# Embedding table 24 of the odd tiles read from SBUF columns by ScalarE; indices spread by TensorE

### Which function is being tuned?

```python
# dense (2048, 13), emb_indices (26, 2048), emb_tables (26, 6250, 128), Wp (479, 512), all float32 but the indices
h = relu(dense @ W0 + b0); h = relu(h @ W1 + b1); mlp = h @ W2 + b2      # 512, 256, 128 wide
emb = jax.vmap(lambda tbl, idx: tbl[idx])(emb_tables, emb_indices)       # an index beyond the table is clamped
T = concatenate([mlp[:, None, :], transpose(emb, (1, 0, 2))], axis=1)    # (2048, 27, 128)
Z = einsum('bnd,bmd->bnm', T, T)                                         # 27x27 dot products per sample
row, col = triu_indices(27, k=1)
y = concatenate([mlp, Z[:, row, col]], axis=1) @ Wp + bp                 # (2048, 512)
```

### What does the change do?

Table 24 of the odd tiles is no longer gathered, which leaves 25 gathers for an even and 23 for an odd tile. At the start the whole table is loaded (3.2 MB, into the space of `vecT`), turned by 50 transposes on TensorE, and copied by VectorE and ScalarE to `columns`, where an embedding is one column of 128 partitions. In each step ScalarE loads the 128 indices of the odd tile into registers, in eight batches of 16 (`pick`), and copies one column for each with a small activation. Three batches lie among the even tile's groups, one ahead of and one behind the packing of its dot products, three among the odd tile's groups; the dot products of the odd tile wait for the last. The row-by-row table is now number 22. The indices of the three special tables are clamped on 128 partitions and spread by small matmuls, where before they were loaded as broadcast rows and clamped there by VectorE. The start is reordered to suit.

```diff
-    PICKED = TABLES - 1
-    BY_ROW = PICKED - 2
-    PIECES = [(0, 2), (2, 13), (13, PICKED)]
+    BY_COLUMN, BY_PRODUCT = TABLES - 2, TABLES - 1
+    GATHERED = TABLES - 1
+    BY_ROW = BY_COLUMN - 2
+    LOCAL = TABLES - BY_ROW
+    PIECES = [(0, 2), (2, 13), (13, TABLES)]
+    CHUNK = 16
+    COLUMN_SLOT = ROW_SLOT
+    STEPS_ACT = ((1, 3, 5), (0, 2, 4))
+    AFTER_ACT = 2
+    assert CHUNK * (sum(len(steps) for steps in STEPS_ACT) + AFTER_ACT) == P
...
-    def group_tables(k):
-        return range(k * GROUP, min(PICKED, (k + 1) * GROUP))
+    def group_tables(s, k):
+        if s != COLUMN_SLOT:
+            return range(k * GROUP, min(GATHERED, (k + 1) * GROUP))
+        return range(k * GROUP, min(BY_COLUMN - 1, (k + 1) * GROUP)) if k < GROUPS - 1 else range(BY_COLUMN - 1, BY_COLUMN)
 
     def pool_tables(s, k):
...
+            for k in range(FIRST_LOADS):
+                load(hot_table, BY_PRODUCT, k, table_loaded)
...
+            for k in range(CUT_LOADS):
+                load(stage, BY_COLUMN, k, stage_loaded)
+            for k in range(FIRST_LOADS, CUT_LOADS):
+                load(hot_table, BY_PRODUCT, k, table_loaded)
...
+            def spread_hot(h, dst):
+                for t in range(4 * h, 4 * h + 4):
+                    mm = pe.matmul(dst[:, (t % 4) * P:(t % 4 + 1) * P],
+                                   local[:, BY_PRODUCT - BY_ROW, t:t + 1].to_broadcast([P, P]), ident[:, :],
+                                   start=True, stop=True)
+                mm.then_inc(idx_turned, 1)
...
+            def turn_idx(n, tiles, dst):
+                for k, t in enumerate(tiles):
+                    mm = pe.matmul(dst[0:1, k * P:(k + 1) * P], local[:, n - BY_ROW, t:t + 1], ident[:, :],
+                                   start=True, stop=True)
+                mm.then_inc(idx_turned, 1)
...
+            pe.wait_ge(idx_copied, 8)
+            for c in range(CUTS):
+                g, place = c // GROUP, c % GROUP
+                if c % LOADED == 0:
+                    pe.wait_ge(stage_loaded[c // LOADED], 32)
+                if place == 0 and g >= TURN_BANKS:
+                    pe.wait_ge((columns_dve, columns_act)[g % 2], (g - TURN_BANKS) // 2 + 1)
+                mm = pe.transpose(turn_banks[g % TURN_BANKS][:, place * CUT:(place + 1) * CUT], stage[:, c, :],
+                                  ident[0:CUT, 0:CUT])
+                if place == GROUP - 1 or c == CUTS - 1:
+                    mm.then_inc(stage_turned, 1)
             pe.wait_ge(mlp_loaded, MLP_LOADS * 16)
+            pe.wait_ge(columns_dve, (TURNS + 1) // 2)
+            pe.wait_ge(columns_act, TURNS // 2)
...
-                            hot_rows(i + 1, BESIDE * (k + 1), min(BESIDE * (k + 2), AHEAD * SET - 2))
+                            hot_rows(i + 1, *BESIDE_ROWS[k:k + 2])
...
+                    if s == COLUMN_SLOT:
+                        pe.wait_ge(picked_act, i + 1)
...
-            act.dma_start(hot_raw[:, :], indices[PICKED:PICKED + 1, :].to_broadcast([P, BATCH])).then_inc(hot_loaded, 16)
...
+            def copy_hot(h, turn):
+                act.wait_ge(idx_turned, turn + 1)
+                act.activation(hot_row[:, 2 * h:2 * h + 2, :, :].rearrange("q i s p -> q (i s p)"), idx_ps[turn],
+                               ACT.Copy).then_inc(idx_copied, 1)
...
+            for h in range(2):
+                act.wait_ge(idx_turned, h + 2)
+                act.activation(near_start[:, h * STEPS // 2:(h + 1) * STEPS // 2, :].rearrange("a i p -> a (i p)"),
+                               idx_ps[1 + h][0:1, :], ACT.Copy,
+                               bias=float(BY_ROW * VOCAB * ROW_BYTES), scale=float(ROW_BYTES)).then_inc(idx_copied, 1)
...
+            for g in range(1, TURNS, 2):
+                act.wait_ge(stage_turned, g + 1)
+                c, m = GROUP * g, min(GROUP, CUTS - GROUP * g)
+                act.activation(column_parts[:, :, c:c + m],
+                               turn_banks[g % TURN_BANKS][:, 0:m * CUT].rearrange("d (c p) -> d p c", p=CUT),
+                               ACT.Copy).then_inc(columns_act, 1)
...
+            def pick(i, chunk):
+                first = chunk * CHUNK
+                _, picks = nc.values_load_multi_w_load_instructions(
+                    column_idx[:, bass.ds(i, 1), first:first + CHUNK].rearrange("a b p -> a (b p)"),
+                    engines=[mybir.EngineType.Activation], min_val=0, max_val=VOCAB - 1,
+                    skip_runtime_bounds_check_because="clamped to the table's rows by VectorE")
+                for p, column in enumerate(picks):
+                    made = act.activation(vecT[COLUMN_SLOT][:, first + p, 1 + BY_COLUMN:2 + BY_COLUMN],
+                                          columns[:, bass.ds(column, 1)], ACT.Copy)
+                if first + CHUNK == P:
+                    made.then_inc(picked_act, 1)
...
+                        if k in STEPS_ACT[s]:
+                            pick(i, STEPS_ACT[s].index(k) + s * (len(STEPS_ACT[0]) + AFTER_ACT))
...
-                                act.activation(vecT[z][:, :, 1 + PICKED], hot_ps[:, z * P:(z + 1) * P], ACT.Copy)\
+                                act.activation(vecT[z][:, :, 1 + BY_PRODUCT], hot_ps[:, z * P:(z + 1) * P], ACT.Copy)\
                                     .then_inc(hot_copied, 1)
+                    if s == 0:
+                        pick(i, len(STEPS_ACT[0]))
                     act.wait_ge(turned, SLOTS * i + s + 2)
...
+                    if s == 0:
+                        pick(i, len(STEPS_ACT[0]) + 1)
                     act.wait_ge(projected, SLOTS * i + s + 1)
...
-            near = near_raw.rearrange("a (p i s) -> a i p s", i=STEPS, s=SLOTS)[:, :, :, ROW_SLOT]
...
-            raw = hot_raw[:, :].rearrange("q (p i s) -> q i s p", i=STEPS, s=SLOTS)
...
+            for q in range(AHEAD + RING):
                 hot_set(0, q)
+            for g in range(0, TURNS, 2):
+                dve.wait_ge(stage_turned, g + 1)
+                c, m = GROUP * g, min(GROUP, CUTS - GROUP * g)
+                dve.tensor_copy(column_parts[:, :, c:c + m],
+                                turn_banks[g % TURN_BANKS][:, 0:m * CUT].rearrange("d (c p) -> d p c", p=CUT))\
+                    .then_inc(columns_dve, 1)
+            dve.wait_ge(idx_copied, 8)
```

More of the change, by code:

```diff
@@ L60, in recommender_kernel @@
     BESIDE = 3
+    BESIDE_ROWS = (3, 6, 9, 12, 15, 18, 23, 23)
     assert CUT * CUTS == VOCAB and SET * SETS == CUTS and SETS % RING == 0
@@ L63, in recommender_kernel @@
     LOADED = CUTS // CUT_LOADS
+    FIRST_LOADS = -(-AHEAD * SET // LOADED)
+    TURNS = -(-CUTS // GROUP)
+    TURN_BANKS = 4
     EVEN = CUT // 16 * 16
@@ L71, in recommender_kernel, with first_of @@
     table_bytes = tables.rearrange("t v d -> (t v d)").rearrange("(a n) -> a n", a=1).bitcast(u8)
-    def group_tables(k):
-        return range(k * GROUP, min(PICKED, (k + 1) * GROUP))
+    def group_tables(s, k):
+        if s != COLUMN_SLOT:
+            return range(k * GROUP, min(GATHERED, (k + 1) * GROUP))
+        return range(k * GROUP, min(BY_COLUMN - 1, (k + 1) * GROUP)) if k < GROUPS - 1 else range(BY_COLUMN - 1, BY_COLUMN)
     def pool_tables(s, k):
-        return [n for n in group_tables(k) if (s, n) != (ROW_SLOT, BY_ROW)]
+        return [n for n in group_tables(s, k) if (s, n) != (ROW_SLOT, BY_ROW)]
+    def first_of(s, k):
+        return group_tables(s, k)[0]
     ctx = ExitStack()
@@ L93, in recommender_kernel @@
         ident = sb("ident", [P, P])
[L94 to L102, removed]
+        raw_idx = sb("raw_idx", [P, TABLES, TILES], i32)
+        clamped = sb("clamped", [P, TABLES, TILES])
+        table_i = sb("table_i", [P, GATHERED], i32)
+        table = sb("table", [P, GATHERED])
+        table_plus = sb("table_plus", [P, GATHERED, TILES])
+        row_idx = sb("row_idx", [P, GATHERED, TILES], i32)
+        below = sb("below", [P, LOCAL, TILES])
+        local = sb("local", [P, LOCAL, TILES])
         near_start = sb("near_start", [1, STEPS, P], i32)
+        column_idx = sb("column_idx", [1, STEPS, P], i32)
+        columns = sb("columns", [P, VOCAB])
+        column_parts = columns[:, :].rearrange("d (p c) -> d p c", c=CUTS)
         cut_i = sb("cut_i", [P, CUTS], i32)
         cut_row = sb("cut_row", [P, CUTS])
-        hot_raw = sb("hot_raw", [P, BATCH], i32)
         hot_row = sb("hot_row", [P, STEPS + 1, SLOTS, P])
@@ L122, in recommender_kernel @@
         wp_pair = sb("wp_pair", [PAIRS + 1, CHUNKS, OUT])
-        rows = [sb(f"rows{s}", [P, PICKED, D]) for s in range(SLOTS)]
-        vecT = [sb(f"vecT{s}", [P, P, N]) for s in range(SLOTS)]
+        rows = [sb(f"rows{s}", [P, GATHERED, D]) for s in range(SLOTS)]
+        vecT_all = sb("vecT", [P, SLOTS, P, N])
+        vecT = [vecT_all[:, s, :, :] for s in range(SLOTS)]
+        stage = vecT_all[:, :, :, :].rearrange("p s b n -> p (s b n)")[0:CUT, 0:CUTS * D]\
+            .rearrange("p (c d) -> p c d", d=D)
```

(136 more changed lines are left out.)

23 lines of the change are left out of this document (8 added, 15 removed).

### Where does the old version spend its time?

The page is one execution under the profiler, slowest core; times in us unless marked ns, Lnnn a source line. Parts: engine busy times, 40 slices in busy tenths (PEclk is TensorE's granted clock), DMA queues, the critical chain, the costliest instruction groups (busy, mean ns, idle before and its releaser), DMA issues.

```text
span 512.0 us, 16008 instructions
## 1 busy us (share of the span) xinstructions
PE 443.0 (87%) x5778; PEld 329.5 (64%) x5778; DVE 217.1 (42%) x587; ACT 102.4 (20%) x230; POOL 373.8 (73%) x400
## 2 busy tenths in 40 slices
PE   4589795898989898998999887998789987899966
PEld 2478573576757777686758665685556866577744
DVE  6974242252544344442534341442424424343423
ACT  3001220122212221222221210212102221122211
POOL 6777777777777777777777777777777777777750
PEclk9799897999999999999999998999979998999978
DMA  9983333333334343433344343433434334343330
GB/s 230 245 148 54 54 77 54 71 59 54 74 53 76 54 73 55 74 55 53 73 77 52 54 73 52 75 56 53 73 55 72 54 54 73 54 74 54 74 47 20
DMA packets 23325, 36.83 MB, mean 72 GB/s; under 512 B 11824, under 2 KB 13744, under 8 KB 23183
## 3 DMA queue, kind: packets, MB, share of 16 engines
q0 software_dynamic: 12544, 25.72, 33.3%
q1 hardware_dynamic: 5492, 4.84, 4.2%
q10 hardware_dynamic: 5276, 6.13, 3.7%
HBM read 32.45 MB, written 4.19 MB: 72 GB/s over the span
## 4 chain that ended last, share of the span: by engine, by line
POOL 36%; PE 31%; issue 16%; SPq 14%; ACT 1%; DMA 1%; DVE 1%; POOLq 0%; ACTq 0%
POOL rows L256 36%; PE hot_ps L282 13%; SPq L237 6%; PE gram_ps L337 5%; SPq L224 4%; PE out_ps L355 4%; PE trans_ps L325 3%; PE mlp_ps L300 2%; SPq L232 2%; PE mlp_ps L297 1%; DVE prod L559 1%; SPq L217 1%; PE out_ps L342 1%; DMA rows<-in_L_rec_emb_tables_dram,row_idx 1%; PE gram_ps L350 0%
## 5 line engine op out<-in xcount | busy, mean ns | idle before, releaser
L256 POOL DMA_INDIRECT rows<-in_L_rec_emb_tables_dram,row_idx x392 | 372.9, 951 | 121.5 <-issue 119.0
L282 PE MATMUL hot_ps<-hot,hot_table 125*128 125x256 f32 x850 | 219.2, 398 | 8.3 <-DVE hot L510 8.3
L282 PEld LDWEIGHTS hot_ps<-hot,hot_table 125*128 125x128 f32 x850 | 159.9, 198 | 48.7 <-issue 28.1
L510 DVE TENSOR_SCALAR hot<-hot_row,cut_row 125x256 f32 (+1 forms) x435 | 135.4, 377 | 34.3 <-PE hot_ps L282 33.4
L543 DVE COPY vecT<-trans_ps 128x512 f32<-128x512 f32 (+1 forms) x56 | 36.5, 651 | 139.5 <-PE trans_ps L325 139.5
L325 PE MATMUL trans_ps<-ident,rows 128*128 128x128 f32 x400 | 64.9, 280 | 22.3 <-DMA rows<-in_L_rec_emb_tables_dram,row_idx 17.0
L337 PE MATMUL gram_ps<-vecT 128*27 128x27 f32 x4096 | 59.1, 195 | 23.2 <-ACT vecT L412 6.2
L325 PEld LDWEIGHTS trans_ps<-ident,rows 128*128 128x128 f32 x400 | 50.5, 144 | 37.8 <-issue 16.2
L337 PEld LDWEIGHTS gram_ps<-vecT 128*27 128x27 f32 x4096 | 48.7, 105 | 38.2 <-issue 23.9
L425 ACT ACTIVATE vecT<-trans_ps 128x512 f32<-128x512 f32 (+1 forms) x56 | 35.7, 637 | 140.8 <-PE trans_ps L325 140.8
L559 DVE STREAM_TRANSPOSE prod<-gram_ps 128x864 f32<-128x864 f32 x16 | 17.3, 1083 | 80.1 <-PE gram_ps L337 80.1
(11 more groups left out here) (46 smaller groups left out, 112.9 us busy)
## 6 DMA issues: line engine op xcount, KB each, us to landing
rows<-in_L_rec_emb_tables_dram SPq DMA_DIRECT2D x1024, 0.5 KB
rows<-in_L_rec_emb_tables_dram,row_idx POOLq DMA_INDIRECT x392, 3.4
out_dram<-out_sb ACTq DMA_DIRECT2D x16, 256.0 KB, 3.3
hot_table<-in_L_rec_emb_tables_dram SPq DMA_DIRECT2D x5, 560.0 KB
hot_raw<-in_r_emb_indices_dram ACTq DMA_DIRECT2D x1, 1024.0 KB, 7.6
w_sb<-in_L_rec_W_dram ACTq DMA_DIRECT2D x1, 512.0 KB
wp_pair<-in_L_rec_Wp_dram SPq DMA_DIRECT2D x14, 26.0 KB
hot_table<-in_L_rec_emb_tables_dram SPq DMA_DIRECT2D x5, 65.0 KB
```

The source lines that it names most:

```text
L256: pool.indirect_dma_start(out=rows[s][:, n, :], out_offset=None, in_=table_rows, in_offset=bass.IndirectOffsetOnAxis(ap=row_idx[:, n, t:t ...
L282: mm = pe.matmul(hot_ps[:, 0:SLOTS * P], hot_table[:, c, :], hot[0:CUT, c % (RING * SET), :], start=(c == 0), stop=(c == CUTS - 1))
L510: made = dve.tensor_scalar(hot[0:CUT, (q % RING) * SET + k, :], hot_row[0:CUT, bass.ds(i, 1), :, :].rearrange("q i s p -> q (i s p)"), cut ...
```

### What were the times without the change?

| what | value |
|---|---|
| median of 3 runs | 513.36 us (512.32 to 514.60) |
| the profiled execution's own time | 513.84 us |
| its span in the trace | 512.0 us |
| PE busy | 443.0 us, 87% of the span |
| POOL busy | 373.8 us, 73% |
| DVE busy | 217.1 us, 42% |
| ACT busy | 102.4 us, 20% |

### Faster or slower?

Run time went up by 2.6%.

The changed kernel takes 525.61 us (median of 4 runs, 524.47 to 528.25) against 512.84 us before: a ratio of 1.0255, 95% interval 1.0233 to 1.0277, so 12.8 us slower. The profiled execution took 524.57 us, with a span of 522.7 us.

The account below looks back on a forecast made before the run. The prediction took GpSimd's gathers as the limit before and TensorE as the limit after, once its step passes 57 us. With 61 us a step, 104 + 7 x 61 = 531 us; it predicted 530 us, between 501 and 572.

Parts of the forecast that it names:

- The limit: Late in the run GpSimd's gathers set the end, 61.5 us a step; TensorE, at 54.9, has about 2 us to spare after the change.
- The gain of 8 gathers: On GpSimd: 8 gathers fewer take away 10 us, so that GpSimd alone would end at 503 us.
- The late start: At the start: ten loads ahead of the row fetches make these about 5 us later.
- The step: TensorE's step: 6 us longer, 61 us, from batches of 2.7 to 4.2 us on ScalarE, nearly all of the third delaying TensorE.
- the delays that the prediction did count: Row fetches about 5 us later; TensorE delayed by nearly all of the third batch and part of the others, 6 us a step.
- the sum: TensorE's end: 104 + 7 x 61 = 531 us.
- The way to the other side: ScalarE's batch takes under 2 us, TensorE stays under 57 us a step, GpSimd ends at 503 us; chance of faster 0.37.

### Why was the prediction right, and which of its terms were not?

The prediction was 530 us (501 to 572), slower; it measured 525.61 us. The main cause is that TensorE became the limit, by longer steps and a late start. The largest part of the loss is the branch at the end of ScalarE's loop, which the prediction did not have: with ScalarE's eight steps written out one after the other, and nothing else changed, the kernel took 509.2 us, 16.4 us less.

**The limit was read rightly.** The prediction took GpSimd's gathers as the limit before, with TensorE about 6 us a step faster, and held that the change would take 10 us from GpSimd and leave TensorE only about 2 us a step to spare. The trace shows it: TensorE's step went from 55.1 to 59.2 us, it starts step 1 at 107.8 us instead of 99.0, and seven such steps end behind GpSimd, whose last gather is issued 31 us before the end of the span (17 us before the change). With ScalarE's loop written out and the third of its eight batches of column copies moved behind the copies that the dot products wait for, TensorE's steps return to 55.4 us and the kernel takes 507.5 us, faster than the 512.8 us of before.

**The gain of 8 gathers: right.** It was put at 10 us, for an end at 503 us. With the loop written out, that batch moved and only a fifth of table 24 loaded at the start, GpSimd ends the run again, at 501.1 us. With the whole table loaded GpSimd ended it at 507.5 us instead: the prediction let GpSimd go by itself, but in its first tiles it waits for TensorE, and the late start holds it there (9.1 us in the changed kernel, 0.3 us before).

**The late start: right in kind, too small.** The prediction put the row-by-row fetch 5 us later, for the issue of ten more loads. It came 11.6 us later, because the 43 loads behind them also took 30.4 us to issue instead of 23.4. With a fifth of the table loaded the fetch began at 33.2 us, as before the change (33.7), and the kernel took 514.95 us, so the start costs about 10.7 us of the measured time while TensorE is the limit. (The prediction read 82 us as the landing of the first fetch; there the transfer of its last row starts, and it lands at 83.6.)

**The step: too large, and from the wrong parts.** The prediction gave a batch of 16 columns 3.2 us, let nearly all of the third delay the dot products, and added parts of the others, 6 us a step in all. (Its own terms give 2.6 us as the lowest cost of a batch, not 2.7.) The step grew by 4.1 us. A batch takes some 2.2 us (0.56 us of register loads that still show, and 1.67 us for 16 copies that start 0.1 us apart); the third delays the dot products by 2.0 us, and the others hardly delay anything. What the prediction did not have at all is ScalarE's branch back: between its store and the first layer copy of a step the engine stands for 3.72 us, of which 1.38 us reach TensorE, and with the eight steps written out this gap is 0.41 us. That is 16.4 us by one line, more than the 6.9 us that moving the third batch alone brought, and the largest single cost found. These gains do not add up (16.4, 6.9 and 10.7 us alone; all three together 24.5 us, from 525.6 to 501.1 us), since GpSimd ends the run as soon as TensorE is fast enough.

What in the branch costs is the length of the code: the same branch takes 0.2 us, with a gap of 0.92 us from one copy to the next, when the column copies are left out and a step has some 57 recorded instructions, as before the change; with some 330 it takes 2.9 to 3.6 us, and in each such gap a packet of the instruction queue starts 1.5 us ahead of ScalarE's next operation. The Trainium skill, page "Runtime: NRT & Kernel Launch", section "Instruction fetch mechanics", says that the instruction memory of most engines holds 512 instructions, refilled in sequence in blocks of 256. The same section of the Trainium skill says that a taken branch whose target lies outside the two blocks held must wait until that code is fetched. The traces agree in that a fetch falls into each long gap and into none of the short ones; at what length of the body it begins was not tested.

**Luck in the outcome.** The direction came out right by a cost that the prediction did not name. With the loop written out, and with the late start and all the batches where the change has them, the kernel took 509.2 us, 0.8% less than before: the delays that the prediction did count, at the size that they had, would not have made the kernel slower. The nearness of 530 to 525.6 us is luck in part too, since errors offset each other: the sum starts step 1 at 104 us (107.8 in the trace), gives seven steps 61 us each (58.8 in the trace, where the last one is shorter than the others), and leaves out the 3.2 us from the last step's end to the end of the span and the 1.9 us by which the time is longer than the span.

**The way to the other side.** The prediction named that a batch takes under 2 us, because the copies overlap and the register loads run during earlier copies, so that TensorE's waits vanish and the time is 503 us. The batch of 2.2 us came close to that, in this way: about half of the 1.02 us of a register load is hidden behind the copy ahead of it. Its place, the branch and the start, not its length, made the loss: with the loop written out and the third batch moved, the same batches cost nothing that shows in the time (507.5 us, against 507.0 us without any column copies; GpSimd ends both runs).

### What carries over to other kernels?

When work is moved off the limiting engine, compare what the move adds to the second engine's step with the slack per step, and to the start as well; here the slack was 2 us a step, and two waits of 1.4 and 2.0 us in places where TensorE needed ScalarE used it up. Small instructions by the hundred are cheap in time but not in code: after such a change look at the loop's branch for a gap without a releaser, and try the loop written out if there is one. Put added work behind what the next engine waits for, not ahead of it.

### What did the runs show of the hardware?

- ScalarE started copies of a single column 0.1 us apart (16 in 1.67 us, each 192 ns long in the trace), each with its own register operation of 37 ns ahead. The Trainium skill, page "ScalarE: Activation LUTs", section "What ACT_TABLE_LOAD costs", gives an activation with immediate scale and bias 186 ns and 0.833 ns for each element. The same section of the Trainium skill says that activations back to back overlap by about 93 ns. An estimate from these two is 187 ns for a copy and 94 ns from one start to the next, and the trace agrees, with 192 and 98 ns.
- A branch back over some 330 recorded instructions of ScalarE took 2.9 to 3.6 us in the changed kernel, with one packet of 8 KB on the instruction queue in each gap; over some 57 it took 0.2 us, with none. The profile does not name the engine that such a packet is for; that it is ScalarE's rests on the timing, which is the same at all 21 branches of the three kernels that keep the long loop.
- Loading 16 registers from SBUF took 1.02 us on ScalarE.
- SyncE's 43 issues behind 3.2 MB more of loads took 0.71 us each instead of 0.55, and 0.52 us with four fifths of that load left out. So they are slower with that load queued ahead of them; what in the queue holds them was not tested.
- A wait of 1.4 us on TensorE was followed in some steps by a granted clock of 0.60 over the next 3.8 us, and ten products took 3.98 us instead of 2.43; in other steps the same wait had no such effect.
